# The last gate and up step of a fused GNN, linear-attention and FFN block: down groups moved behind it, its product rows on another engine

**Profiler page.** The page is one execution under the profiler, slowest core; times in us unless marked ns, Lnnn a source line. Parts: engine busy times, 40 slices in busy tenths (PEclk is TensorE's granted clock), DMA queues, the critical chain, the costliest instruction groups (busy, mean ns, idle before and its releaser), DMA issues.

```text
span 486.4 us, 9576 instructions
## 1 busy us (share of the span) xinstructions
PE 458.8 (94%) x2748; PEld 389.7 (80%) x2748; DVE 398.0 (82%) x967; ACT 326.3 (67%) x783; POOL 179.1 (37%) x173
## 2 busy tenths in 40 slices
PE   3999999999899799999999999989999999999993
PEld 2788788789776477778887888878999999999983
DVE  5858645476888788896887888789999999999986
ACT  5286465613357868877888885368877887778761
POOL 3319300800400000000000000006899999999993
PEclk9999999999999999999999999999999999999997
DMA  8976332200023422332222211211011111100005
GB/s 309 355 252 216 94 104 64 86 1 2 7 89 100 132 58 79 96 98 67 67 67 73 89 51 34 77 34 55 2 32 34 32 34 33 34 11 3 0 10 203
DMA packets 34026, 38.75 MB, mean 80 GB/s; under 512 B 2350, under 2 KB 23246, under 8 KB 33968
## 3 DMA queue, kind: packets, MB, share of 16 engines
q1 hardware_dynamic: 33696, 37.69, 24.7%
q10 hardware_dynamic: 272, 0.36, 0.2%
HBM read 31.16 MB, written 6.89 MB: 78 GB/s over the span
## 4 chain that ended last, share of the span: by engine, by line
PE 70%; DVE 15%; issue 5%; ACT 5%; DVEq 2%; DMA 1%; SPq 1%
PE ps L1332 25%; PE ps L1624 20%; PE ps L1640 10%; PE ps L1428 5%; PE ps L1552 4%; DVE key_hot L1088 2%; DMA x_sb<-in_x 1%; PE ps L1348 1%; DVE lo_hot L1084 1%; PE ps L1322 1%; PE ps L1484 1%; DVE stats L899 1%; PE ps L1419 1%; DVE xn L912 1%; DVE x_sb L1216 1%
## 5 line engine op out<-in xcount | busy, mean ns | idle before, releaser
L568 POOL TENSOR_TENSOR up_s<-gate_s,up_s 128x512 f32<-128x512 f32 (+2 forms) x33 | 36.1, 1095 | 198.9 <-DVE up_s L1260 198.9
L1624 PE MATMUL ps<-xnT_h,t_w 128*128 128x384 f32 (+2 forms) x264 | 94.1, 357 | 1.2 <-DVE gate_s L1260 0.9
L1624 PE MATMUL ps<-xnT_l,t_w 128*128 128x384 f32 (+2 forms) x264 | 92.8, 352 | 0.0
L577 POOL TENSOR_TENSOR accT<-down_s,accT 128x512 f32<-128x512 f32 (+2 forms) x62 | 68.1, 1100 | 9.9 <-ACT down_s L819 8.8
L1084 DVE TENSOR_TENSOR lo_hot<-iota,edge 125x256 f16<-125x256 f16 x122 | 51.3, 421 | 22.8 <-PE ps L1428 14.0
L1332 PE MATMUL ps<-w_h,xnT_h 128*128 128x512 f32 (+1 forms) x160 | 66.3, 414 | 2.8 <-ACT ps L755 2.2
L1260 DVE SCALAR_TENSOR_TENSOR gate_s<-ps,sc,gate_s 128x512 f32<-128x512 f32 (+2 forms) x99 | 63.7, 644 | 1.1 <-ACT gate_s L819 0.5
L1332 PE MATMUL ps<-w_l,xnT_h 128*128 128x512 f32 (+1 forms) x160 | 63.7, 398 | 0.0
L1260 DVE SCALAR_TENSOR_TENSOR up_s<-ps,sc,up_s 128x512 f32<-128x512 f32 (+2 forms) x99 | 63.6, 642 | 0.0
L1332 PE MATMUL ps<-w_h,xnT_l 128*128 128x512 f32 (+1 forms) x160 | 63.3, 396 | 0.0
L1088 DVE TENSOR_SCALAR key_hot<-iota,edge 125x320 f16<-125x320 f16 x244 | 62.2, 297 | 0.1
(11 more groups left out here) (165 smaller groups left out, 1022.0 us busy)
## 6 DMA issues: line engine op xcount, KB each, us to landing
piece<-in_L_ffn_w_gate SPq DMA_DIRECT2D x11, 256.0 KB, 3.9
piece<-in_L_ffn_w_up SPq DMA_DIRECT2D x11, 256.0 KB, 3.7
piece<-in_L_ffn_w_down SPq DMA_DIRECT2D x11, 256.0 KB, 3.8
raw_f<-in_L_ffn_w_gate SPq DMA_DIRECT2D x11, 256.0 KB, 2.8
raw_f<-in_L_ffn_w_up SPq DMA_DIRECT2D x11, 256.0 KB, 2.9
ternary_gate_up<-t_out SPq DMA_DIRECT2D x22, 128.0 KB, 2.9
raw_f<-in_L_ffn_w_down SPq DMA_DIRECT2D x11, 256.0 KB, 3.1
tb_w<-ternary_gate_up SPq DMA_DIRECT2D x11, 256.0 KB, 2.8
```

The source lines that it names most:

```text
L568: pool.tensor_tensor(up_s[:, full_of(t) % 3, 0:w], gate_s[:, full_of(t) % 2, 0:w], up_s[:, full_of(t) % 3, 0:w], ALU.mult).then_inc(hid_re ...
L577: pool.tensor_tensor(acc_rows(t, slot), down_s[:, (add_turn(t, slot) - 1) % 3, 0:c1 - c0], acc_rows(t, slot), ALU.add).then_inc(added, 1)
L1624: last = pe.matmul(group_rows(t, slot), t_w[:, j % 3, part, n, :], xnT[q][:, n, c0:c1], start=(q == 0), stop=(q == 1))
```

**Old kernel.**

| what | value |
|---|---|
| median of three runs | 488.35 us (488.26 to 489.56) |
| the profiled execution, its own time | 488.25 us |
| its span in the profile | 486.4 us |
| TensorE (PE) busy | 458.8 us, 94% |
| VectorE (DVE) busy | 398.0 us, 82% |
| ScalarE (ACT) busy | 326.3 us, 67% |
| GpSimd (POOL) busy | 179.1 us, 37% |
| PE's share of the chain that ended last | 70% |

**Task.**

```python
def _L0_ffn_ref(x, w_gate, w_up, w_down):      # FFN_DIM = 1408
    gate = _bitlinear(x, w_gate)
    up = _bitlinear(x, w_up)
    h = jax.nn.silu(gate) * up
    return _bitlinear(h, w_down)
...
x = x + _L0_ffn_ref(_layernorm(x)[None], w_gate, w_up, w_down)[0]
```

**Patch.** In the step (10, 2), called END, TensorE now computes all eight gate and up groups ahead of the four down groups. VectorE adds u3 right behind g3 and computes the product of silu and up and, after d1 and d3, the low part of that step; GpSimd did both before. ScalarE does the silu and the high part of END inside that step, with d0 between them. In the step (11, 1) d0 and d2 go to ScalarE and GpSimd, as those of (11, 0) do; VectorE added them from PSUM before.

```diff
-        SLOTS = [FULL_SLOTS if j < FT else LAST_SLOTS for j, c in STEPS]
-        ACT_SLOTS = [("g0", "u0", "d0", "d2") if j < FT else ("d0", "d2") if c == 0 else () for j, c in STEPS]
+        END = STEP_OF[FT - 1, CH - 1]
+        END_SLOTS = ("g0", "u0", "g1", "u1", "g2", "u2", "g3", "u3") + LAST_SLOTS
+        SLOTS = [END_SLOTS if t == END else FULL_SLOTS if j < FT else LAST_SLOTS for t, (j, c) in enumerate(STEPS)]
+        ACT_SLOTS = [("g0", "u0", "d0", "d2") if j < FT else ("d0", "d2") if c < CH - 1 else () for j, c in STEPS]
...
+        def hidden_low(eng, t):
...
+            eng.tensor_tensor(hT[1][j % 3][:, c0:c1], up_s[:, full_of(t) % 3, 0:c1 - c0],
+                               hT[0][j % 3][:, c0:c1].bitcast(F32), ALU.subtract).then_inc(hl_last if t == END else hl_ready, 1)
+        def hidden(eng, t):
...
+            eng.tensor_tensor(up_s[:, full_of(t) % 3, 0:w], gate_s[:, full_of(t) % 2, 0:w], up_s[:, full_of(t) % 3, 0:w],
+                               ALU.mult).then_inc(hid_last if t == END else hid_ready, 1)
...
             for t, (j, c) in enumerate(STEPS):
-                if is_full(t - 1):
-                    hidden(t - 1)
+                if is_full(t - 1) and t - 1 != END:
+                    hidden(pool, t - 1)
                 if "d0" in ADD_SLOTS[t]:
                     add_down(t, "d0")
-                if is_full(t - 1):
-                    hidden_low(t - 1)
+                if is_full(t - 1) and t - 1 != END:
+                    hidden_low(pool, t - 1)
...
+                if t == END:
+                    silu(t)
                 if "d0" in ACT_SLOTS[t]:
                     down_scaled(t, "d0")
...
-                if is_full(t - 1):
+                if is_full(t - 1) and t - 1 != END:
                     hidden_high(t - 1)
+                if t == END:
+                    hidden_high(t)
                 if "d2" in ACT_SLOTS[t]:
                     down_scaled(t, "d2")
...
                 if j < FT:
                     gate_add(t, 3)
+                if t == END:
+                    up_add(t, 3)
+                    hidden(dve, t)
                 if "d0" in DVE_SLOTS[t]:
                     down_add(t, "d0")
                 down_add(t, "d1")
                 if "d2" in DVE_SLOTS[t]:
                     down_add(t, "d2")
-                if j < FT:
+                if j < FT and t != END:
                     up_add(t, 3)
                 down_add(t, "d3")
+                if t == END:
+                    hidden_low(dve, t)
...
+                if t == END:
+                    gate_up(t, "g2")
+                    gate_up(t, "u2")
+                    gate_up(t, "g3")
+                    gate_up(t, "u3")
...
                 down(t, "d0")
-                if j < FT:
+                if j < FT and t != END:
                     gate_up(t, "g2")
```

More of the change, by code:

```diff
@@ L231, in gnn_mix_ffn_kernel @@
                                                     sem("hl_ready"))
+        hid_last, hl_last = sem("hid_last"), sem("hl_last")
         added = sem("added")
@@ L409, in out_chunk @@
                           ).then_inc(out_done, 16)
+        def hidden_low(eng, t):
+            j, c = STEPS[t]
+            c0, c1 = FFN_CHUNKS[c]
+            eng.wait_ge(hh_ready, full_of(t) + 1)
+            eng.tensor_tensor(hT[1][j % 3][:, c0:c1], up_s[:, full_of(t) % 3, 0:c1 - c0],
+                               hT[0][j % 3][:, c0:c1].bitcast(F32), ALU.subtract).then_inc(hl_last if t == END else hl_ready, 1)
+        def hidden(eng, t):
+            w = FFN_CHUNKS[STEPS[t][1]][1] - FFN_CHUNKS[STEPS[t][1]][0]
+            eng.wait_ge(silu_ready, full_of(t) + 1)
+            eng.wait_ge(dve_ev, dve_turn(t, "u3"))
+            eng.tensor_tensor(up_s[:, full_of(t) % 3, 0:w], gate_s[:, full_of(t) % 2, 0:w], up_s[:, full_of(t) % 3, 0:w],
+                               ALU.mult).then_inc(hid_last if t == END else hid_ready, 1)
         block = ctx.enter_context(nc.Block())
@@ L555, in _ @@
             pool.memset(zero16[:, :], 0.0).then_inc(gnn_const, 1)
[L557 to L569, removed]
             def add_down(t, slot):
@@ L839, in hidden_high @@
                 c0, c1 = FFN_CHUNKS[c]
-                act.wait_ge(hid_ready, full_of(t) + 1)
+                if t == END:
+                    act.wait_ge(hid_last, 1)
+                else:
+                    act.wait_ge(hid_ready, full_of(t) + 1)
                 if j >= 3:
@@ L1659, in _ @@
                     normed_T(NT - 1)
+                if t == END:
+                    gate_up(t, "g2")
+                    gate_up(t, "u2")
+                    gate_up(t, "g3")
+                    gate_up(t, "u3")
                 if j >= 1:
                     pe.wait_ge(td_ready, j)
-                    pe.wait_ge(hl_ready, full_of(STEP_OF[j - 1, c]) + 1)
+                    if STEP_OF[j - 1, c] == END:
+                        pe.wait_ge(hl_last, 1)
+                    else:
+                        pe.wait_ge(hl_ready, full_of(STEP_OF[j - 1, c]) + 1)
                 down(t, "d0")
-                if j < FT:
+                if j < FT and t != END:
                     gate_up(t, "g2")
```

**Forecast.** The end was taken as bound by bytes: about 1.5 MB from about 481.1 us takes 4.0 us, to 485.1, turning 0.85 us gained on the engines into 0 to 0.5 us lost; predicted 488.5 us, range 487.5 to 489.3.

**After the run.** About level: a run takes 0.2% more time than it did.

The changed kernel is slower by a little: 488.97 us (median of 22 runs, 488.82 to 490.98) against 488.13 us (487.57 to 489.56), a ratio of 1.002 with a 95% interval of [1.0014, 1.0027], or 0.84 us. The profiled span is 487.1 us instead of 486.4.

The account below looks back on a forecast made before the run.

Parts of the forecast that it names:

- The gain on the engines: Last step's serial chain: with product and low part on VectorE, its last addition ends near 481.6, 0.85 us gained.
- VectorE's product: Product of silu and up in END, moved from GpSimd: estimated at 0.5 us, ending near 477.1.
- The loss on the bytes: Final transfers: chunk 1's bytes slide into chunk 2's, turning the engines' gain into 0 to 0.5 us lost.
- The rate: Transfers at the end: some 375 GB/s, so about 1.5 MB takes 4.0 us.
- the start: Transfers at the end: bytes flow from about 481.1 on, after GpSimd's four additions at 0.95 to 1.01 us each.
- The rival that these additions stretch to 1.3 us each: GpSimd's additions stretch beside VectorE's new work, chunk 1 leaves a microsecond later: 489.6 us; no separate chance given.
- The rival way, in which the queues overlap better and the gain shows: Final transfers overlap better than the sum, so the 0.85 us gain shows: 487.5 us; no separate chance given.

**Why the prediction was right in its mechanism and small in its size.**

**Forecast: 488.5 us in a range of 487.5 to 489.3, most likely within 0.3% of before. Measured: 488.97 against 488.13 us, 0.2% slower.** The time lies in the range, but that says little, for the range would also have held a gain of 0.6 us. The cause is the one that was named: the end is no longer set by the engines but by the bytes of the result, because the two sums of chunk 1 that moved to GpSimd complete that chunk about 1.7 us later. Counted from the first matmul of the last gate and up step, it was complete at 479.6 - 471.9 = 7.7 us before the change, by VectorE, and is complete at 481.1 - 471.7 = 9.4 us after it, by GpSimd. These rows, of VectorE before and of GpSimd after, end with the last sums of chunk 1:

```profile
476.90 2.68 DVE L1260 SCALAR_TENSOR_TENSOR accT<-ps,sc,accT 128x354 f32<-128x354 f32 x5
477.99 3.10 POOL L580 TENSOR_TENSOR accT<-down_s,accT 128x354 f32<-128x354 f32 x3 [0.18 <-ACT down_s L822]
```

What shows that these bytes cost the time: with the two transfers of chunk 1 left out, the changed kernel took 487.76 us, 1.2 us less, with the same engine times; with the same transfers left out, the kernel before took 488.01 us, which can't be told from its 488.18 in the same comparison.

**The gain on the engines was right.** 0.85 us was forecast for the last sum, and it came 0.89 us earlier. VectorE's product was put at 0.5 us and took 0.53, where GpSimd took 0.94; the high part follows it with 0.18 us of idle time instead of 1.57 on ScalarE; and VectorE has six sums in a row behind the low part, of 3.11 us in all.

**The loss on the bytes was right in kind and too small.** The sentence that failed is the sum "about 1.5 MB must flow from about 481.1 on, which takes 4.0 us, to 485.1", and with it "0 to 0.5 us lost". By its own figures the sum gives 0.5 us, 485.1 against the 484.6 of before, and the forecast of 488.5 allowed only 0.15 over the 488.35 us known then. Counted from the first matmul of the last gate and up step, the bytes were to end at 13.2 us and ended at 13.5; before they ended at 12.6, so they end 0.9 us later, and the kernel takes 0.84 us longer. Two terms were off, each by 0.1 to 0.2 us. The rate: 375 GB/s was read from the best slices of the kernel before, but over the 4.2 us that the DMA engines were full the mean was 355 GB/s, which makes 4.2 us instead of 4.0. And the start: the first bytes were to flow 9.2 us after that matmul and flowed at 9.3 (481.05 - 471.71). They wait for GpSimd's chain, whose four additions were taken at 0.95 to 1.01 us each, but the second of them took 1.18 us, as this row of the changed kernel's timeline shows:

```profile
477.99 1.18 POOL L580 TENSOR_TENSOR accT<-down_s,accT 128x354 f32<-128x354 f32 x1 [0.18 <-ACT down_s L822]
```

The one ahead of it, of the same shape, took 0.94. The long one starts while VectorE makes the low part from two operands in SBUF (477.84 to 478.36). The Trainium skill, "SBUF — State Buffer", section "SBUF: two separate sides", says that VectorE and GpSimd share a pair of ports, that a VectorE operation with two SBUF inputs holds it against a GpSimd operation that reads SBUF, and that the later one is blocked until the first is through. The trace agrees in kind, with 0.24 us of stretch where the two overlap by 478.36 - 477.99 = 0.37 us; with the sums of step (11, 1) put back on VectorE, the addition beside the low part took 1.18 us again. No run moved the two apart, so the cause of the stretch is argued and not shown. The rival that these additions stretch to 1.3 us each, for a time of 489.6 us, came in this one only and not in full: the other three took 0.94 to 1.01 us.

**The rival way, in which the queues overlap better and the gain shows, did not come.** From 481.0 us the DMA engines have a share of 1.00, so there was nothing to overlap. That the last transfer is issued by ScalarE and the others by SyncE adds no engines: from 483 to 484 us the two queues (packets, MB, share of the 16 DMA engines) divide them,

```profile
q10 hardware_dynamic: 169, 0.24, 65.3%
q1 hardware_dynamic: 97, 0.12, 33.5%
```

which is what the Trainium skill, "DMA: Bandwidth & Descriptors", section "Issuing engines are not separate DMA queues", says of transfers that different engines start.

**What stays open:** the exact split of the 0.84 us. With the two sums put back on VectorE the kernel took 488.5 us, which lies between the two and whose interval touches that of the changed kernel; with the two sums moved alone it took 488.3 us, which can't be told from before. Nor was a kernel run in which SyncE issues the first half of chunk 2 ahead of the second half of chunk 1; it was complete at 480.40 and issued at 481.58.

**What to carry to other kernels.**

At the end of a kernel count two chains, that of the engines and that of the bytes that still have to leave, and ask of every move which of the two it shortens. A result that is complete early hides its transfer under the work that follows; work given to a slower engine that is "off the path" can take that cover away, and then a shorter engine chain only makes the transfers meet. Take the rate for such a sum from a long full stretch, not from its best slices.

**What the runs showed of the hardware.**

I had not expected a thin tail of the transfers. In five of the six profiles the rate falls from about 350 GB/s to 20 and stays there for 0.7 to 0.9 us before the last packet, as in the slices "13 27 20 20" of the changed kernel without the transfers of chunk 1. In the sixth, with the two sums moved alone, there is one such slice, and the transfer that ScalarE issues landed 2.6 us after its issue instead of 3.3 to 4.2. In each of the five, one packet of queue 14 (instructions) falls among the last transfers; in the kernel before, from 482 to 483 us (packets, MB, share of 16 engines):

```profile
q14 instruction: 1, 0.01, 4.4%
```

In the sixth there is none from 479 to 486 us. 4.4% of 16 engines for 1 us is 0.7 us of one engine (0.3 us in the profile with the smallest such share, 1.9%), so that engine's share of the last packets would come that much later; 20 GB/s is also about what one engine of 16 has of 350. But the tail is 0.7 to 0.8 us where the packet had 1.9% and 0.9 us where it had 4.1 or 4.4%, so the packet's own time does not give the tail's length. It is one profile against five and was not tested. The kernels before and after both have the tail, so it does not make the difference between them, but it is as long as that difference.
